# A decoder layer on eight cores: where the key weights of the cross attention are centred, and in which order

## The chip, the cores and the metric

The kernel runs on the 8 cores of one Trainium2 chip. The cores split the batch of 16 and exchange nothing. The metric is the device time of the slowest core, in microseconds; the time before is the median of 3 runs. On each core five engines run their own instruction streams: TensorE (PE in the rows) multiplies matrices, VectorE (DVE), ScalarE (ACT) and GpSimd (POOL) work element by element, SyncE (SP) mostly issues DMA transfers. They wait for each other through semaphores.

## The reference

One layer with three parts, each added to x. The part that matters here is the key projection of the cross attention.

```python
x = x + attn(_layernorm(x), ...)     # 16 heads of 128, rotary, causal, b_O
x = x + xattn(_layernorm(x), ctx_2048, ...)
x = x + ffn(_layernorm(x), ...)      # 16 experts, top 4
# in xattn, over 1500 context tokens for each batch entry:
kvx = einsum('bsi,oi->bso', cond, w_kv_x)
kx, vx = split(kvx, 2)
kx = _ln(kx.reshape(b, sc, 8, 128), kxln_w, kxln_b)   # mean off, over each head's 128
```

The mean of a head's 128 key values is linear in the context, so the kernel takes it off the weights instead: for each input row of the key weights and each head, the mean over the head's 128 columns is subtracted once ("centred weights"), and the layer norm of the keys needs only the deviation.

## The kernel before

The program has four phases: attention, cross attention's own tokens, context, experts. Within the attention phase the orders of all engines come from one table of times: every step (a name and a number) gets a time worked out from the constants `A_...` (lines 317 to 333), `attention_order()` sorts the steps, and each engine goes through the sorted list and emits its own share of each step. The numbers are a ranking only; at run time the engines wait on semaphores. SyncE's loads are ordered by `attention_loads()` in the same way.

Two streams are interleaved on TensorE in this phase. One is the attention: `project c` (12 chunks of 512 columns of the Q, K and V weights, loaded to a ring of four buffers, `w`), then for Q and K chunks `copy` (ScalarE, bias already added, into `biased`), `rotate` (rotary: one product on VectorE, two on GpSimd), `rotated` (VectorE adds them into `tok`), `turn` (TensorE transposes `tok`), `turn_read` (ScalarE), `score` and so on. The other is the context's key units: `k_project u` multiplies 125 context tokens by 512 columns of the centred key weights. It is done in three products of numbers rounded to fp32r: upper by upper, upper tokens by lower weights (what the rounding left), lower tokens by upper weights. `k_square` (ScalarE) and `k_sums` (VectorE) follow.

The key weights lie in a 128 x 2 x 1024 tile, `wk_raw` (printed `spare`), loaded in two halves from ScalarE's DMA queue. They are handled in quarters of 128 x 512 (four heads). Before, a quarter n goes through: `key_centre n` (VectorE: sum over each head, times 1/128, subtract in place), `key_hi n` (ScalarE: one rounding copy into `wk_hi`), `key_lo n` (VectorE: `wk_raw` minus `wk_hi` into `wk_lo`). `k_project 0` needs quarters 0 and 1, `k_project 2` quarters 2 and 3. Later `keys_turn` transposes the centred `wk_raw` on TensorE for the queries (L678).

The context tokens go through `ctx_hi` (ScalarE rounds 250 tokens into `cT_hi`) and `ctx_lo` (GpSimd: L187, the rest into `cT_lo`). Three staging buffers hold the raw tokens, so SyncE's load for part n + 3 waits for `ctx_lo n`, and all that stands behind it in SyncE's queue waits too. In SyncE's order the load that waits for `ctx_lo 0` stands directly ahead of the fourth chunk of weights (w3), and the one that waits for `ctx_lo 1` stands ahead of the scale vectors and the fifth chunk (for `project 4`).

On ScalarE `turn_x` is the copy of the transposed, normalised x into `a_xT`, which every `project` reads. The attention's biases are loaded as two small transfers into `a_b_raw`; VectorE rounds them (L549, L550) ahead of its first `key_centre`.

Of the kernel before, what the change touches and what calls it, by code (L numbers as in the profile page):

```python
# [8 lines left out]
F32 = mybir.dt.float32  # L9
# [15 lines left out]
KC = C // 128  # L25
# [288 lines left out]

A_VALUES = 1.27
A_CHUNK_LAGS = {"copy": 0.6, "rotate": 1.07, "rotated": 2.05, "turn": 1.62, "turn_read": 2.06}
A_HEAD_LAGS = {"score": 2.65, "mask": 3.92, "sign": 3.67, "exp": 4.82, "sum": 5.43, "weigh": 5.74, "turn_w": 5.78, "turn_w_read": 6.51, "mix": 7.48, "mix_read": 8.81, "out": 10.17, "add": 11.26}
A_UNIT_LAGS = {"k_project": 0.11, "k_square": 0.76, "k_sums": 1.75}  # L320
A_UNIT_PARTS = ((14, 0.39, 12.18), (10, 12.44, 15.89))
A_POWER_LAG = 4.41

A_CONTEXT = {"key_centre": (-5.8, -5.78, -0.8, 0.42), "key_hi": (-1.67, -0.16, 1.05, 1.59), "key_lo": (-1.81, -1.66, 1.27, 2.86)}
A_SCALES = 6.4
A_PART_LAGS = {"ctx_hi": -2.5, "ctx_lo": 0.16}
A_TURN_KEYS = {"keys_turn": 4.97, "keys_turn_read": 4.84}

A_FIRST_LOADS = {"x": -13.15, "biases": -7.48, "tables": -5.62, "vectors": 0.45, "out_bias": 0.64}
A_FIRST_WEIGHTS = (-10.29, -4.52, -2.59, -0.21)  # L330
A_KEY_LOADS = (-6.79, -4.78)
A_WEIGHT_LEAD = 3.4
# [44 lines left out]
def attention_phase(nc, k):  # L377
    order = attention_order()
    keys = KeyUnits(k)
    with ExitStack() as ctx:  # L380
        def sb(name, shape, dt=F32):
            return ctx.enter_context(nc.sbuf_tensor(f"a_{name}", shape, dt))

        def sig(name):
            return k.sig(f"a_{name}")
# [9 lines left out]
        crossed = [k.spare[1][0:T2, KC * G * D + j * CH:KC * G * D + (j + 1) * CH] for j in range(2)]  # L395
        ab, sg = sb("ab", [T2, HC, T2]), sb("sg", [T2, HC, T2])
        zT = sb("zT", [128, HC, T2])
        w_mean = sb("w_mean", [128, KC, HC])
        bo = sb("bo", [T2, C])

        loaded, x_loaded, b_loaded = k.loaded, sig("x_loaded"), k.b_loaded
# [2 lines left out]
        wo_loaded = k.wo_loaded  # L404
        pool_step = sig("pool_step")
        ident_done, b_zeroed, b_ready = sig("ident_done"), sig("b_zeroed"), k.b_ready
        wk_centred = sig("wk_centred")
        wk_turned, wk_turn_read = sig("wk_turned"), k.wk_turn_read
        normed, x_turned, x_copied = k.normed, k.x_turned, sig("x_copied")
        biased_done, cosined, crossed_done, tok_done = sig("biased_done"), sig("cosined"), sig("crossed_done"), sig("tok_done")  # L410
# [45 lines left out]
        def scalar(act):  # L456
# [3 lines left out]
            for step, n in order:  # L460
# [1 line left out]
                    act.wait_ge(x_turned, 1)  # L462
                    act.activation(xT[:], k.tp[:, 0:KC, :], ACT.Copy).then_inc(x_copied, 1)
                if step == "key_hi":
                    act.wait_ge(wk_centred, n + 1)
                    act.activation(wk_quarter(k.wk_hi, n), wk_quarter(wk_raw, n), ACT.Copy).then_inc(k.wk_hi_done, 1)
                if step == "ctx_hi":
                    keys.split_hi(act, n)
                if step == "copy":
# [39 lines left out]
        def gpsimd(pool):  # L509
# [11 lines left out]
            for step, n in order:  # L521
                if step == "ctx_lo":
                    keys.split_lo(pool, n)
                if step == "rotate":
                    i = rope_n(n)
                    if i == 0:
                        pool.wait_ge(tables_loaded, 16)
                    pool.wait_ge(biased_done, i + 1)
                    wait(pool, tok_done, i - 1)
                    src = biased[i % 2].rearrange("p (h e two) -> p h e two", h=HC, two=2)  # L530
                    dst = crossed[i % 2].rearrange("p (h e two) -> p h e two", h=HC, two=2)
                    sin = k.tables[:, T_SIN:T_SIN + D // 2].unsqueeze(1).to_broadcast([T2, HC, D // 2])
                    nsin = k.tables[:, T_SIN + D // 2:T_SIN + D].unsqueeze(1).to_broadcast([T2, HC, D // 2])
                    pool.tensor_tensor(dst[:, :, :, 0], src[:, :, :, 1], nsin, ALU.mult)
                    pool.tensor_tensor(dst[:, :, :, 1], src[:, :, :, 0], sin, ALU.mult).then_inc(crossed_done, 1)
                if step == "weigh":
                    pool.wait_ge(inverted, n + 1)
                    pool.tensor_tensor(k.sc[n % 2][:], k.sc[n % 2][:], k.sm[:, n % 2, :].unsqueeze(2).to_broadcast([T2, HC, T2]),
                                       ALU.mult).then_inc(weighed, 1)
                if step == "k_power":  # L540
                    keys.power(pool, n)

        def vector(dve):
            link = k.in_turn.on(dve)
# [1409 lines left out]
```

## Time and profile before

| what | value |
|---|---|
| median of 3 runs | 403.76 us (401.93 to 404.19) |
| the profiled execution, its own time | 402.9 us |
| its span, slowest core (core 0) | 401.1 us |
| spans of the eight cores | 395.6 to 401.1 us |
| TensorE busy | 371.6 us, 93% |
| VectorE, ScalarE, GpSimd busy | 245.6, 226.8, 141.7 us |
| DMA | 53.21 MB, mean 133 GB/s |

The span goes from the first to the last instruction of a core; the run's own time is 1.8 us above it. The share of busy time is of the whole span: TensorE's idle time lies in a few places, of which the first 40 us are one.

### The profile page before, as it was taken

The page shows a single profiled execution, that of the slowest core. Times are in us where ns is not written, and L with a number is a line of the kernel's source. Part 1 is how long each engine was busy: PE and PEld are TensorE (multiplying, and loading weights), DVE is VectorE, ACT ScalarE, POOL GpSimd, SP SyncE. Part 2 cuts the span into 40 slices and gives each one's busy share as a digit, 9 for nine tenths or more (in the row PEclk, how much of TensorE's full clock was granted, in tenths as well). Part 3 has the DMA queues.
Part 4 walks back from the last instruction along what each step waited for, and adds up shares of the span by engine and source line. Part 5 has one row for each costly group of instructions (what it writes and reads, how often), then busy time and mean ns, then how long its engine had stood idle before and what let it go on. Part 6 is the DMA issues. An engine that isn't in the chain of part 4 may idle for free.

```text
span 401.1 us, 5894 instructions; the slowest of 8 cores (395.6 to 401.1 us)
## 1 busy us (share of the span) xinstructions
PE 371.6 (93%) x2009; PEld 299.1 (75%) x2009; DVE 245.6 (61%) x564; ACT 226.8 (57%) x452; POOL 141.7 (35%) x129
## 2 busy tenths in 40 slices
PE   4697999998999998988899999998999999889997
PEld 4355766886766775677679999997999988757775
DVE  1873746653684677872554465338336475799994
ACT  1253676543757776561878567356546664546642
POOL 2232458648356453571103021003110154534430
PEclk9599999999999999998999999999999999998999
DMA  6938171650564320016586514134452038999500
GB/s 128 320 91 210 61 232 31 187 180 0 126 156 139 132 98 6 12 68 146 129 204 171 148 45 149 45 77 117 116 137 99 26 107 249 333 302 337 180 1 13
DMA packets 21133, 53.21 MB, mean 133 GB/s; under 512 B 2816, under 2 KB 7888, under 8 KB 20976
## 3 DMA queue, kind: packets, MB, share of 16 engines
q1 hardware_dynamic: 20288, 51.53, 44.4%
q10 hardware_dynamic: 816, 1.30, 1.6%
q8 instruction: 17, 0.28, 0.3%
q14 instruction: 12, 0.10, 0.1%
HBM read 52.62 MB, written 0.21 MB: 132 GB/s over the span
## 4 chain that ended last, share of the span: by engine, by line
PE 65%; DVE 16%; DMA 6%; ACT 6%; issue 4%; POOL 2%; SPq 1%; DVEq 0%; POOLq 0%; ACTq 0%
PE banks L1432 15%; PE banks L222 11%; PE banks L1410 10%; PE banks L1679 4%; PE banks L1418 4%; PE banks L634 3%; PE banks L972 3%; PE banks L1693 3%; DMA a_b_raw<-attn_b_dram 2%; DMA w<-w_dram 2%; PE banks L669 2%; ACT c_P L1248 2%; DMA inv_dev<-deviation_rows 1%; DVE c_P L1349 1%; DVE kss L206 1%
## 5 line engine op out<-in xcount | busy, mean ns | idle before, releaser
L1364 DVE TENSOR_TENSOR PT_lo<-banks,PT_hi 125x512 fp32r<-125x512 f32 x42 | 27.7, 685 | 38.0 <-ACT PT_hi L1261 37.9
L1261 ACT ACTIVATE PT_hi<-banks 125x512 fp32r<-125x512 f32 x42 | 23.8, 596 | 37.9 <-PE banks L1418 37.9
L1432 PE MATMUL banks<-PT_hi,c_c_hi 125*128 125x256 f32 (+1 forms) x144 | 44.3, 308 | 0.2 <-issue 0.2
L1432 PE MATMUL banks<-PT_lo,c_c_hi 125*128 125x256 f32 (+1 forms) x144 | 43.3, 301 | 0.0
L1432 PE MATMUL banks<-PT_hi,c_c_lo 125*128 125x256 f32 (+1 forms) x144 | 43.3, 300 | 0.0
L1320 POOL TENSOR_TENSOR c_c_lo<-sq,c_c_hi 125x768 fp32r<-125x768 f32 x8 | 14.9, 1871 | 78.3 <-ACT c_c_hi L1294 78.3
L180 ACT ACTIVATE sq<-banks 125x512 f32<-125x512 f32 x48 | 28.8, 599 | 23.0 <-PE banks L222 22.8
L206 DVE TENSOR_REDUCE kss<-sq 125x4 f32<-125x512 f32 x48 | 32.4, 681 | 14.2 <-ACT sq L180 13.9
L198 POOL TENSOR_TENSOR krs<-kss,mhalf 125x16 f32<-125x16 f32 x12 | 35.4, 2948 | 1.0
L1410 PE MATMUL banks<-cT_hi,q_hi 128*128 128x500 f32 x84 | 35.0, 416 | 0.6 <-ACT rows L237 0.6
L1410 PE MATMUL banks<-cT_hi,q_lo 128*128 128x500 f32 x84 | 33.5, 399 | 0.0
L1410 PE MATMUL banks<-cT_lo,q_hi 128*128 128x500 f32 x84 | 33.3, 396 | 0.0
L634 PE MATMUL banks<-w,a_xT 128*112 128x512 f32 x48 | 24.6, 639 | 6.1 <-DMA w<-w_dram 6.1
L1255 ACT ACTIVATE c_P<-c_P,c_rsum 128x500 f32<-128x500 f32 x42 | 28.5, 704 | 2.5 <-DVE c_rsum L1359 2.5
L1248 ACT ACTIVATE c_P<-c_P,c_ebias 128x1500 f32<-128x1500 f32 x14 | 21.7, 1549 | 13.7 <-DVE c_ebias L1355 13.7
L1418 PE MATMUL banks<-ident,c_P 128*125 128x128 f32 x168 | 24.2, 278 | 4.6 <-ACT c_P L1255 3.4
L1349 DVE CUSTOM_DVE_ANT_0 c_P<-banks,inv_dev 128x1500 f32<-128x1500 f32 x12 | 20.6, 1719 | 12.1 <-PE banks L1410 12.1
L1418 PEld LDWEIGHTS banks<-ident,c_P 128*125 128x125 f32 x168 | 22.0, 187 | 8.0 <-ACT c_P L1255 6.4
L1432 PEld LDWEIGHTS banks<-PT_hi,c_c_hi 125*128 125x128 f32 x144 | 27.2, 189 | 0.7 <-issue 0.4
L1432 PEld LDWEIGHTS banks<-PT_lo,c_c_hi 125*128 125x128 f32 x144 | 27.3, 189 | 0.5
L1432 PEld LDWEIGHTS banks<-PT_hi,c_c_lo 125*128 125x128 f32 x144 | 27.3, 189 | 0.0
L972 PE MATMUL banks<-w,b_xq 128*112 128x512 f32 x48 | 22.6, 594 | 0.7 <-ACT tok L840 0.7
(300 smaller groups left out, 929.5 us busy)
## 6 DMA issues: line engine op xcount, KB each, us to landing
w<-w_dram SPq DMA_DIRECT2D x24, 512.0 KB, 6.3
d_w_raw<-w_dram SPq DMA_DIRECT2D x8, 512.0 KB, 10.3
d_w<-w_dram SPq DMA_DIRECT2D x15, 256.0 KB, 11.1
stageT<-ctxT_dram SPq DMA_DIRECT2D x14, 250.0 KB, 6.0
sq<-ctx_dram SPq DMA_DIRECT2D x8, 375.0 KB
stageT<-proj_w_dram SPq DMA_DIRECT2D x9, 256.0 KB, 5.5
spare<-attn_wo_dram SPq DMA_DIRECT2D x4, 512.0 KB, 5.7
sq<-w_dram SPq DMA_DIRECT2D x4, 512.0 KB, 10.1
```

The lines of the kernel that those rows point to most:

```text
L180: act.activation(k.sq[u % 4], k.p_keys[u % 2][0:TT_C], ACT.Square, scale=float(D) ** -0.5).then_inc(k.k_squared, 1)
L198: pool.tensor_tensor(out, sums, half, ALU.pow).then_inc(k.k_powed, 1)
L206: dve.tensor_reduce(out, k.sq[u % 4], AX_X, ALU.add).then_inc(k.k_summed, 1)
L222: ins = pe.matmul(k.p_keys[u % 2][0:TT_C].rearrange("p g e -> p (g e)"), x[:, kc, t0:t0 + TT_C], w[:, kc, half * CH:(half + 1) * CH], star ...
L634: pe.matmul(k.pj[n % 2], xT[:, kc, :], k.w[n % NW][:, kc, :], start=kc == 0, stop=False)
L972: ins = pe.matmul(k.pj[n % 2], xq[:, X_SOURCE[kind], kc, :], k.w[(NA + n) % NW][:, kc, :], start=kc == 0, stop=kc == KC - 1)
L1248: act.activation(P[i % 2][:], P[i % 2][:], ACT.Exp, scale=SCALE, bias=ebias[:, i % 2:i % 2 + 1], accum_out=esum[:, i % 4:i % 4 + 1]).then_ ...
L1255: act.mul(at, at, rsum[:, i % 4:i % 4 + 1]).then_inc(scaled, 1)
L1364: dve.tensor_tensor(k.PT_lo[0:TT_C, at[0], at[1], :], turned_at(i, r), k.PT_hi[0:TT_C, at[0], at[1], :].bitcast(F32), ALU.subtract).then_i ...
L1410: ins = pe.matmul(scores(i)[:, t, :], x[:, kc, b, m * QR:(m + 1) * QR], c[:, kc, :], start=n == 0, stop=n == len(terms) - 1)
L1418: ins = pe.transpose(turned_at(i, r)[:, a, :], P[i % 2][:, j * TT_C:(j + 1) * TT_C], k.ident[:])
L1432: ins = pe.matmul(mixed_at(n, kc), c[:, j, kc * 128:(kc + 1) * 128], p[0:TT_C, slots(n), j, :], start=j == 0 and t == 0, stop=j == NT_C - ...
```

## The change

The mean of a quarter is still summed on VectorE, but it is multiplied by -1/128 and kept for all four quarters (`w_mean` has four places now, semaphore `wk_meant`). The raw weights are not centred first. ScalarE's rounding becomes four `Identity` activations of 128x128, each with one head's negative mean as its bias. VectorE's lower part becomes four `scalar_tensor_tensor` of 128x128, (raw + negative mean) minus upper. The raw weights are centred in place afterwards, by one GpSimd instruction for each quarter, the new step `key_even`, behind `key_lo` of that quarter; `keys_turn` waits for it. The arithmetic is the same up to rounding. The table of times has new numbers too, so steps move on all engines, and `biases` is issued earlier.

```diff
-A_CHUNK_LAGS = {"copy": 0.6, "rotate": 1.07, "rotated": 2.05, "turn": 1.62, "turn_read": 2.06}
+A_CHUNK_LAGS = {"copy": 0.82, "rotate": 1.57, "rotated": 1.79, "turn": 1.24, "turn_read": 1.87}
...
-A_FIRST_LOADS = {"x": -13.15, "biases": -7.48, "tables": -5.62, "vectors": 0.45, "out_bias": 0.64}
+A_FIRST_LOADS = {"x": -13.15, "biases": -12, "tables": -5.62, "vectors": 0.45, "out_bias": 0.64}
...
                 if step == "key_hi":
-                    act.wait_ge(wk_centred, n + 1)
-                    act.activation(wk_quarter(k.wk_hi, n), wk_quarter(wk_raw, n), ACT.Copy).then_inc(k.wk_hi_done, 1)
+                    act.wait_ge(wk_meant, n + 1)
+                    for h in range(HC):
+                        at = slice(h * D, (h + 1) * D)
+                        ins = act.activation(wk_quarter(k.wk_hi, n)[:, at], wk_quarter(wk_raw, n)[:, at], ACT.Identity,
+                                             bias=w_mean[:, n, h:h + 1])
+                    ins.then_inc(k.wk_hi_done, 1)
...
+                if step == "key_even":
+                    pool.wait_ge(k.wk_lo_done, n + 1)
+                    heads = wk_quarter(wk_raw, n).rearrange("p (h e) -> p h e", h=HC)
+                    pool.tensor_tensor(heads, heads, w_mean[:, n, :].unsqueeze(2).to_broadcast([128, HC, D]), ALU.add).then_inc(wk_centred, 1)
...
                     dve.wait_ge(wk_loaded[n // KC], 16)
-                    heads, mean = wk_quarter(wk_raw, n).rearrange("p (h e) -> p h e", h=HC), w_mean[:, n % KC, :]
-                    link(dve.tensor_reduce(mean, heads, AX_X, ALU.add))
-                    link(dve.tensor_scalar(mean, mean, 1.0 / D, None, ALU.mult))
-                    dve.tensor_tensor(heads, heads, mean.unsqueeze(2).to_broadcast([128, HC, D]),
-                                      ALU.subtract).then_inc(wk_centred, 1)
+                    mean = w_mean[:, n, :]
+                    link(dve.tensor_reduce(mean, wk_quarter(wk_raw, n).rearrange("p (h e) -> p h e", h=HC), AX_X, ALU.add))
+                    dve.tensor_scalar(mean, mean, -1.0 / D, None, ALU.mult).then_inc(wk_meant, 1)
                 if step == "key_lo":
+                    dve.wait_ge(wk_meant, n + 1)
                     dve.wait_ge(k.wk_hi_done, n + 1)
-                    dve.tensor_tensor(wk_quarter(k.wk_lo, n), wk_quarter(wk_raw, n), wk_quarter(k.wk_hi, n).bitcast(F32),
-                                      ALU.subtract).then_inc(k.wk_lo_done, 1)
+                    for h in range(HC):
+                        at = slice(h * D, (h + 1) * D)
+                        ins = dve.scalar_tensor_tensor(wk_quarter(k.wk_lo, n)[:, at], wk_quarter(wk_raw, n)[:, at], w_mean[:, n, h:h + 1],
+                                                       wk_quarter(k.wk_hi, n)[:, at].bitcast(F32), ALU.add, ALU.subtract)
+                    ins.then_inc(k.wk_lo_done, 1)
```

The tables move steps. ScalarE from its first activation on, before: `a_xT` is `turn_x`, `cT_hi` is `ctx_hi`, `wk_hi` is `key_hi`, `spare_51` is `copy`, `sq` is `k_square`, `qT` the first `turn_read`.

```order
5 L463 ACTIVATE a_xT<-banks 128x224
6 L173 ACTIVATE cT_hi<-stageT 128x2x250
7 L466 ACTIVATE wk_hi<-spare_52 128x512 x2
8 L473 ACTIVATE spare_51<-banks 112x512
9 L466 ACTIVATE wk_hi<-spare_52 128x512
10 L180 ACTIVATE sq<-banks 125x512
11 L173 ACTIVATE cT_hi<-stageT 128x2x250
12 L466 ACTIVATE wk_hi<-spare_52 128x512
13 L473 ACTIVATE spare_51<-banks 112x512
```

The same place on ScalarE in the changed kernel:

```order
5 L173 ACTIVATE cT_hi<-stageT 128x2x250
6 L468 ACTIVATE wk_hi<-spare_52,a_w_mean 128x128 x4
7 L463 ACTIVATE a_xT<-banks 128x224
8 L468 ACTIVATE wk_hi<-spare_52,a_w_mean 128x128 x8
9 L173 ACTIVATE cT_hi<-stageT 128x2x250
10 L477 ACTIVATE spare_51<-banks 112x512
11 L180 ACTIVATE sq<-banks 125x512
12 L477 ACTIVATE spare_51<-banks 112x512
13 L486 ACTIVATE qT<-banks 128x448
14 L180 ACTIVATE sq<-banks 125x512
15 L468 ACTIVATE wk_hi<-spare_52,a_w_mean 128x128 x4
```

`turn_x` now stands behind the first `ctx_hi` and the first `key_hi`, and the first `copy` stands behind three quarters of upper parts and the second `ctx_hi`; the fourth quarter stands behind the second `copy`.

GpSimd behind the layer norm's power, in the changed kernel; before, the two L187 (`ctx_lo 0` and `ctx_lo 1`) had only the four rotary products (two `rotate` steps) between them and nothing of `spare_52<-spare_52`:

```order
13 L549 TENSOR_TENSOR spare_52<-spare_52,a_w_mean 128x512
14 L187 TENSOR_TENSOR cT_lo<-stageT,cT_hi 128x2x250
15 L549 TENSOR_TENSOR spare_52<-spare_52,a_w_mean 128x512
16 L538 TENSOR_TENSOR spare_52<-spare_51,tables 112x256
17 L539 TENSOR_TENSOR spare_52<-spare_51,tables 112x256
18 L538 TENSOR_TENSOR spare_52<-spare_51,tables 112x256
19 L539 TENSOR_TENSOR spare_52<-spare_51,tables 112x256
20 L187 TENSOR_TENSOR cT_lo<-stageT,cT_hi 128x2x250
```

`key_even 0` stands ahead of `ctx_lo 0` and `key_even 1` behind it.

TensorE behind its second chunk, before (`project 1`, `k_project 1`, and then the transposes of `turn 0`), is followed by the same place in the changed kernel:

```order
12 L634 MATMUL banks<-w,a_xT 112x512 x2
13 L638 MATMUL banks<-q_lo,hot 112x512
14 L222 MATMUL banks<-wk_hi,cT_hi 125x512
15 L222 MATMUL banks<-wk_lo,cT_hi 125x512
16 L222 MATMUL banks<-wk_hi,cT_lo 125x512
17 L222 MATMUL banks<-wk_hi,cT_hi 125x512
18 L222 MATMUL banks<-wk_lo,cT_hi 125x512
19 L222 MATMUL banks<-wk_hi,cT_lo 125x512
20 L644 MATMUL banks<-ident,tok 128x112 x4
```

In the changed kernel the rows at this place are these:

```order
12 L644 MATMUL banks<-w,a_xT 112x512 x2
13 L648 MATMUL banks<-q_lo,hot 112x512
14 L654 MATMUL banks<-ident,tok 128x112 x4
15 L222 MATMUL banks<-wk_hi,cT_hi 125x512
16 L222 MATMUL banks<-wk_lo,cT_hi 125x512
17 L222 MATMUL banks<-wk_hi,cT_lo 125x512
```

`turn 0` moved ahead of `k_project 1`.

## Rows read from the trace of the kernel before

**Rows 1.** The view of the cores: span and mean granted clock.

```profile
core 0: 401.1 us, clock 0.979
core 1: 396.8 us, clock 0.983
...
core 4: 398.8 us, clock 0.978
```

**Rows 2.** The chain that ended last, in order of time: start, us, what.

```profile
2.21 9.23 DMA a_b_raw<-attn_b_dram
...
25.46 1.59 POOL cT_lo L187
...
28.00 8.54 DMA w<-w_dram
...
36.59 1.97 PE banks L634 x4
...
97.04 1.98 PE banks L669 x8
```

**Rows 3.** TensorE in order of time, core 0: start, us, line, what, count.

```profile
10.58 2.52 PE L634 MATMUL banks<-w,a_xT 128*112 128x512 f32 x4 [3.39 <-DMA w<-w_dram]
...
15.58 0.79 PE L222 MATMUL banks<-wk_hi,cT_hi 128*125 128x512 f32 x1 [2.05 <-ACT wk_hi L466]
...
19.34 3.23 PE L634 MATMUL banks<-w,a_xT 128*112 128x512 f32 x4
...
24.42 1.88 PE L634 MATMUL banks<-w,a_xT 128*112 128x512 f32 x4
...
28.16 1.88 PE L634 MATMUL banks<-w,a_xT 128*112 128x512 f32 x4
```

**Rows 4.** TensorE in order of time, core 1.

```profile
27.55 1.88 PE L634 MATMUL banks<-w,a_xT 128*112 128x512 f32 x4
...
33.08 1.88 PE L634 MATMUL banks<-w,a_xT 128*112 128x512 f32 x4
...
93.45 1.98 PE L669 MATMUL banks<-spare,a_zT 128*112 128x256 f32 x8 [0.63 <-ACT a_zT L499]
```

**Rows 5.** ScalarE in order of time, core 0.

```profile
6.10 0.36 ACT L463 ACTIVATE a_xT<-banks 128x224 f32<-128x224 f32 x1 [2.14 <-PE banks L619]
12.25 0.62 ACT L173 ACTIVATE cT_hi<-stageT 128x500 fp32r<-128x500 f32 x1 [5.80 <-DMA stageT<-ctxT_dram]
14.89 0.63 ACT L466 ACTIVATE wk_hi<-spare 128x512 fp32r<-128x512 f32 x1 [2.02 <-DVE spare L558]
...
16.95 0.58 ACT L473 ACTIVATE spare<-banks 112x512 f32<-112x512 f32 x1
...
42.54 1.23 ACT L490 ACTIVATE a_ab<-a_ab,mx 112x112 f32<-112x112 f32 x4
```

**Rows 6.** VectorE in order of time, core 0.

```profile
12.63 0.69 DVE L556 TENSOR_REDUCE a_w_mean<-spare 128x4 f32<-128x512 f32 x1
13.35 0.78 DVE L557 TENSOR_SCALAR a_w_mean<-a_w_mean 128x4 f32<-128x4 f32 x1
14.17 0.69 DVE L558 TENSOR_TENSOR spare<-spare,a_w_mean 128x512 f32<-128x512 f32 x1
...
24.68 1.33 DVE L562 TENSOR_TENSOR wk_lo<-spare,wk_hi 128x512 fp32r<-128x512 f32 x1
```

**Rows 7.** GpSimd in order of time, core 0.

```profile
12.95 1.16 POOL L187 TENSOR_TENSOR cT_lo<-stageT,cT_hi 128x500 fp32r<-128x500 f32 x1 [8.06 <-ACT cT_hi L173]
...
24.73 0.73 POOL L535 TENSOR_TENSOR spare<-spare,tables 112x256 f32<-112x256 f32 x1
25.42 1.62 POOL L187 TENSOR_TENSOR cT_lo<-stageT,cT_hi 128x500 fp32r<-128x500 f32 x1
```

**Rows 8.** The first load of key weights: its issue and its landing.

```profile
L457 ACTq DMA_DIRECT2D spare<-ctx_wk_dram x1: 645/645/645, 0.8 to 0.8; - x1
...
DMA to landing us min/median/max: 9.0/9.0/9.0
```

More of the change, by code:

```diff
@@ L312, in in_order @@
     return [(name, n) for time, name, n in sorted(steps, key=lambda step: step[0])]
-A_VALUES = 1.27
-A_CHUNK_LAGS = {"copy": 0.6, "rotate": 1.07, "rotated": 2.05, "turn": 1.62, "turn_read": 2.06}
-A_HEAD_LAGS = {"score": 2.65, "mask": 3.92, "sign": 3.67, "exp": 4.82, "sum": 5.43, "weigh": 5.74, "turn_w": 5.78, "turn_w_read": 6.51, "mix": 7.48, "mix_read": 8.81, "out": 10.17, "add": 11.26}
-A_UNIT_LAGS = {"k_project": 0.11, "k_square": 0.76, "k_sums": 1.75}
+A_VALUES = 1.26
+A_CHUNK_LAGS = {"copy": 0.82, "rotate": 1.57, "rotated": 1.79, "turn": 1.24, "turn_read": 1.87}
+A_HEAD_LAGS = {"score": 2.05, "mask": 2.81, "sign": 3.56, "exp": 4.24, "sum": 5.16, "weigh": 5.05, "turn_w": 5.69, "turn_w_read": 6.39, "mix": 7.43, "mix_read": 9.3, "out": 10.12, "add": 11.37}
+A_UNIT_LAGS = {"k_project": 0.11, "k_square": 0.76, "k_sums": 1.68}
 A_UNIT_PARTS = ((14, 0.39, 12.18), (10, 12.44, 15.89))
 A_POWER_LAG = 4.41
-A_CONTEXT = {"key_centre": (-5.8, -5.78, -0.8, 0.42), "key_hi": (-1.67, -0.16, 1.05, 1.59), "key_lo": (-1.81, -1.66, 1.27, 2.86)}
+A_CONTEXT = {"key_centre": (-8.76, -5.15, -0.78, 1.14), "key_hi": (-3.56, -2.94, -1.14, 2.01), "key_lo": (-1.7, -1.7, 1.41, 3.15), "key_even": (-0.32, 1.43, 4.05, 5.96)}
 A_SCALES = 6.4
-A_PART_LAGS = {"ctx_hi": -2.5, "ctx_lo": 0.16}
-A_TURN_KEYS = {"keys_turn": 4.97, "keys_turn_read": 4.84}
-A_FIRST_LOADS = {"x": -13.15, "biases": -7.48, "tables": -5.62, "vectors": 0.45, "out_bias": 0.64}
+A_PART_LAGS = {"ctx_hi": -3.96, "ctx_lo": 0.07}
+A_TURN_KEYS = {"keys_turn": 4.09, "keys_turn_read": 5.38}
+A_FIRST_LOADS = {"x": -13.15, "biases": -12, "tables": -5.62, "vectors": 0.45, "out_bias": 0.64}
 A_FIRST_WEIGHTS = (-10.29, -4.52, -2.59, -0.21)
@@ L397, in attention_phase @@
         zT = sb("zT", [128, HC, T2])
-        w_mean = sb("w_mean", [128, KC, HC])
+        w_mean = sb("w_mean", [128, 2 * KC, HC])
         bo = sb("bo", [T2, C])
@@ L406, in attention_phase @@
         ident_done, b_zeroed, b_ready = sig("ident_done"), sig("b_zeroed"), k.b_ready
-        wk_centred = sig("wk_centred")
+        wk_meant, wk_centred = sig("wk_meant"), sig("wk_centred")
         wk_turned, wk_turn_read = sig("wk_turned"), k.wk_turn_read
```

## The prediction

> **What bounds the kernel now.** I read the cores first, then the chain that ended last, then each engine in order of time over the first 40 us.
>
> The slowest core is core 0, 401.1 us; core 1 needs 396.8 and core 4 398.8 [rows 1]. The chain of core 0 goes in its first part through one late transfer: GpSimd's second `ctx_lo` ends at 27.05, SyncE stands behind it (it waits for it with a context load, then issues the scale vectors), the weights of `project 4` are issued at 28.00 and land 8.54 us later, and TensorE starts `project 4` at 36.59 [rows 2]. Core 1 starts the same matmuls at 33.08 [rows 4]. At the last `out` the two stand at 97.04 and 93.45, 3.59 us apart where it was 3.51 [rows 2, 4]: from `project 4` on TensorE runs through, and a delay there is carried to the end, where the spans differ by 4.3 us. So the change is worth what it moves in the start of `project 4`, on the slowest core.
>
> Two things can set that start. On core 0 it is the load. The other is TensorE's own row of work: `project 3` starts at 28.16 on core 0 [rows 3]; from it to `project 4` there are two more units and a score, 5.53 us on core 1 (27.55 to 33.08 [rows 4]), where they run without a wait, so the work would have been ready at 33.7, and 2.9 us are lost to the load.
>
> **The change part by part.** I replay core 0 with the durations of the rows.
>
> *Biases earlier.* They landed at 11.44 behind the first weights [rows 2] and held VectorE's first sum to 12.63 [rows 6]. Now they stand ahead of the weights. The key weights land at 0.75 + 9.0 = 9.8 [rows 8], so the sum can start there. Means 0 and 1 are there at 10.7 and 11.6 (0.69 and about 0.17 each, nothing on GpSimd); the 0.78 in [rows 6] is the same small instruction waiting for GpSimd's `cT_lo` [rows 7]. Four subtractions of 0.69 on VectorE go away [rows 6].
>
> *Upper parts.* One copy of 0.63 [rows 5] becomes four activations. The nearest row is four Exp with a bias, 112 wide: 1.23 [rows 5]. I take 1.3; the bounds are 1.2 and 4 x 0.63 = 2.5. The Trainium skill ("ScalarE: Activation LUTs", What ACT_TABLE_LOAD costs) gives 280 ns + 0.833 ns an element for an activation with a pointer bias and 93 ns of overlap, an estimate of 1.27 for the four; the row of Exp agrees with it.
>
> *ScalarE's order.* The first `ctx_hi` still waits for its load at 12.25 [rows 5], to 12.87; `key_hi 0` ends at 14.1; only then comes `turn_x`, which was done at 6.46 [rows 5]. `x` is there at 14.4, and `project 0` starts then, not at 10.58 [rows 3]: 3.8 us later. It takes 3 us at the low clock and ends at 17.4. `k_project 0`, at 15.58 before, starts at 17.4.
>
> *Lower parts and GpSimd.* Four `scalar_tensor_tensor` of 128x128, for one subtraction of 0.69 over 512 columns [rows 6]: a quarter of that each is the lower bound, 0.7 together, the whole of it each the upper, 2.8; I take 1.0, near the lower one, as ScalarE's short instructions in a row [rows 5] lose little to their fixed part. `key_lo 0` ends at 15.1, and `key_even 0`, priced as `cT_lo` at 1.16 (0.7 to 1.6) [rows 7], holds GpSimd to 16.3. Here the engines collide: VectorE's `key_lo 1` (upper part ready at 15.5) meets it. The rows show such pairs taking turns, not sharing: at 24.68 a subtraction of 0.68 takes 1.33 beside a rotary product, and `cT_lo` at 25.42 takes 1.62 instead of 1.16 [rows 6, 7]. So I add durations: `key_lo 1` ends between 17.2 and 18.3, `ctx_lo 0` between 17.4 and 18.3, against 14.11. The Trainium skill ("SBUF — State Buffer", SBUF: two separate sides) has this as an exclusive lock of the shared port pair in which the loser blocks; by it the sum stays as it is, while engines that shared freely would give `ctx_lo 0` at 17.4.
>
> *`k_project 0` and 1.* The third product waits for `ctx_lo 0`, so the unit ends at 19.8 (19.34 before [rows 3]). `project 1` takes 2 us if the clock is back by then, 3.3 if not (3.23 for four matmuls at the low clock, 1.88 at the high one [rows 3]): end at 21.8 to 23.1.
>
> *`turn 0`.* `key_hi 2` needs mean 2, which comes behind `key_lo 1` and may wait for `key_even 1`: 18.2 to 19.4. Then 1.3 for `key_hi 2` and 0.5 for `ctx_hi 1`, so `copy 0`, at 16.95 before [rows 5], comes at 20 to 21 and ends by 21.6. Cosine product, two products on GpSimd of 0.73 [rows 7] and the addition follow in turn: 2.2 to 2.7, `tok` at 22.8 to 24.3. And `turn 0` now stands ahead of `k_project 1`, which used to cover this. TensorE idles there for about 1.5 us (0.5 to 2.5). Then `turn 0` 0.4 and `k_project 1` 1.4: `project 2` starts at 26.1, against 24.42 [rows 3]. The fourth quarter is behind the next square on ScalarE and done just in time. `project 3` would start at 29.9 and `project 4` be ready at 35.4, 1.7 later than the 33.7 without the load.
>
> *The load on core 0.* GpSimd has both `rotate` steps ahead of `ctx_lo 1`, as before. The first starts with `copy 0` at 21.6, ends at 23.6, the second at 25.4, and `ctx_lo 1` ends at 27.0 with the collisions (25.5 to 28.2). Before: 27.05. SyncE issues the weights 0.95 later and they need 8.54: `project 4` at 36.5 (35.0 to 37.7), against 36.59. TensorE's 1.7 us of lateness lie inside the wait that is there already.
>
> *The fourth weights.* Their issue waits for `ctx_lo 0`, so it goes from about 14.6 to 18.8. They are needed at 29.9, 11.1 us later, more than the 8.54 of the later load; the cost is nothing, and 1 to 2 us if the landing takes 12.
>
> *`key_even`, later.* Four times 1.16 on GpSimd. Nothing waits long for it: two are done before `keys_turn 0`. Later steps have slightly less slack; I add 0.3 us.
>
> **Sum.** Core 0: -0.1 + 0.3 = +0.2 on 401.1. The others lose up to 1.7: core 4 comes to 400.5, just under it [rows 1]. The profiled execution's own 402.9 becomes 403.1 to 403.3; the median of the runs lies 0.86 above that execution, which gives 404.1. Noise in which core is last adds upward only, since the others close up: 404.2.
>
> **The rivals.**
> - *TensorE's row sets the pace (slower).* Its place is the first `copy` and `turn 0`. If `tok` comes at 25.5 or later, or the fourth weights land late, `project 4` is ready beyond 36.6 on core 0 and the load no longer covers it. The same late `copy` pushes `rotate` and `ctx_lo 1`, and with it the load. At 38 to 39.5 it costs 1.5 to 3 us: 405.3 to 406.8. For it: three things were put ahead of `copy 0` and it depends on collisions that I only bounded. Against: GpSimd's chain needed three steps to 27.05 before, too, and the second `copy` is hardly later. Chance 0.27.
> - *The earlier means pay (faster).* If VectorE and GpSimd interleave well and the clock is back before `project 1`, `copy 1` ends at 22.4 and `ctx_lo 1` at 25.5, so the load is issued 1.5 us earlier; if it then also lands as quickly as on core 1, where `project 4` is not held by it, TensorE's row decides, at 34 to 35. Gain 1.5 to 2.6: 401.2 to 402.3. Chance 0.20.
> - *It doesn't do anything here.* The means come earlier, but the upper parts wait for `ctx_hi` at 12.87 anyway, and the wait is only elsewhere. That is the forecast's mechanism too and gives 403.8 to 404.5.
>
> **How the numbers follow.** Forecast, hidden lateness within 1.2 us of before: chance 0.53, 403 to 405.3. The range reaches into both rivals: 401.6 to 406.6. About 0.5%, 2 us, is what a measurement can tell from no change. Faster by more: most of the second rival, 0.17. Slower by more: the upper two thirds of the first and a tail of the forecast, 0.22. Within: 0.61.
>
> **What would show it.** In the changed profile: the first mean near 9.8 us; `a_xT` at about 14; the first `project` waiting for ScalarE, not for a DMA; TensorE waiting for VectorE's `tok` ahead of `turn 0`; `project 2` at 26; the fifth weights issued at 28 and `project 4` at 36.5 on core 0 and 34.8 on core 1. I am wrong if TensorE shows a wait of over 3 us at `turn 0`, if `ctx_lo 1` ends far from 27, or if new waits between 40 and 94 us come to over 1 us.

## The result, and the profile after

The changed kernel needs 405.81 us (median of 19 runs), the kernel before, run beside it, 401.66: a ratio of 1.0112 (95% interval 1.009 to 1.0134), slower by more than the 0.5% that can be told from no change. Some executions of either kernel ran with one die at a lower clock (6 of the 19 and 3 of the 19); they are left out of the ratio and of every mean over executions below, and without them the medians are 405.6 and 401.1.

The time lies in the predicted range (401.6 to 406.6), and it is only 1.6 off the forecast of 404.2, but that closeness is luck. The forecast was a change of +0.4 us on the 403.76 of three runs; measured is +4.2 on the 401.66 of more runs. The base was 2.1 us too high, and this hid more than half of the error in the change. The rival with `turn 0` as its place is what happened. Its 405.3 to 406.8 holds the result by the same luck: as a change it had 1.5 to 3 us.

The profiled execution of the changed kernel is the fastest of its 19 (403.27 us), so the profiles show less than the whole loss: the mean span of the eight cores is 397.3 in the profile before and 400.3 in this one, 3.0 apart, where the means over many executions are 396.8 (78 executions of the kernel before, run beside the experiments) and 401.5 (13), 4.7 apart. The cores of the changed kernel:

```profile
core 0: 401.5 us, clock 0.983
core 1: 400.7 us, clock 0.979
```

Core 0, which the chain of before explained, is only 0.4 us longer. Core 1 lost 3.9 [rows 1]. The last `out` starts at 97.31 on TensorE as a mean over the eight cores, where it was 94.66: 2.65 of the 3.0 us are there before the attention ends. TensorE of core 0 in order of time answers to [rows 3]:

```profile
12.89 3.73 PE L644 MATMUL banks<-w,a_xT 128*112 128x512 f32 x4 [6.10 <-DMA w<-w_dram]
...
19.20 1.88 PE L644 MATMUL banks<-w,a_xT 128*112 128x512 f32 x4
...
25.16 0.60 PE L654 MATMUL banks<-ident,tok 112*128 112x112 f32 x4 [3.86 <-DVE tok L596]
...
28.04 2.44 PE L644 MATMUL banks<-w,a_xT 128*112 128x512 f32 x4
...
37.87 1.88 PE L644 MATMUL banks<-w,a_xT 128*112 128x512 f32 x4
```

`project 0` is 2.3 us later than before, `project 1` is not later at all (19.20 against 19.34) and runs at the high clock, and then TensorE stands for 3.86 us ahead of `turn 0`, for VectorE's `tok`. `project 4` has no wait for its load any more and starts 1.28 us later than before. Core 1, against [rows 4]:

```profile
10.90 3.01 PE L644 MATMUL banks<-w,a_xT 128*112 128x512 f32 x4 [2.85 <-ACT a_xT L463]
...
22.41 1.01 PE L654 MATMUL banks<-ident,tok 112*128 112x112 f32 x4 [4.33 <-DVE tok L596]
...
35.35 1.88 PE L644 MATMUL banks<-w,a_xT 128*112 128x512 f32 x4
...
96.43 1.98 PE L679 MATMUL banks<-spare,a_zT 128*112 128x256 f32 x8 [0.63 <-ACT a_zT L503]
```

Here `project 4` is 2.27 us later and the last `out` 2.98. So 0.7 us more is lost behind `project 4`; I can place 0.27 of it, a wait for VectorE at 71.75 that before did not have (0.25 to 0.29 on every core).

The means over the eight cores show how much was won first and then lost. `project 1` starts at 17.18 instead of 19.00 and takes 1.88 instead of 3.06, so it ends 3.0 us earlier than before. Then TensorE waits 3.95 us at `turn 0`, and `project 4` starts 1.96 later than before, at 36.22 instead of 34.26.

The chain of core 0 goes straight through the wait:

```profile
13.74 2.71 DVE wk_lo L571 x4
...
17.64 1.28 ACT wk_hi L468 x4
18.92 0.51 ACT cT_hi L173
19.43 0.49 ACT spare L477
20.05 1.32 POOL spare L538
...
22.16 2.95 DVE tok L596
25.16 0.60 PE banks L654 x4
25.77 2.48 PE banks L222 x6
28.25 2.24 PE banks L644 x4
...
32.50 1.72 PE banks L644 x4
```

The sum of two 112x512 operands into `tok` takes 2.95 us, where a VectorE subtraction of 128x512 that met GpSimd took 1.33 before [rows 6]. What GpSimd does meanwhile (start, us):

```profile
13.58 1.04 POOL L549 TENSOR_TENSOR spare<-spare,a_w_mean 128x512 f32<-128x512 f32 x1 [9.27 <-DVE wk_lo L571]
14.57 1.21 POOL L187 TENSOR_TENSOR cT_lo<-stageT,cT_hi 128x500 fp32r<-128x500 f32 x1
...
21.32 0.74 POOL L539 TENSOR_TENSOR spare<-spare,tables 112x256 f32<-112x256 f32 x1
22.02 0.74 POOL L538 TENSOR_TENSOR spare<-spare,tables 112x256 f32<-112x256 f32 x1
22.71 0.74 POOL L539 TENSOR_TENSOR spare<-spare,tables 112x256 f32<-112x256 f32 x1
23.40 1.16 POOL L187 TENSOR_TENSOR cT_lo<-stageT,cT_hi 128x500 fp32r<-128x500 f32 x1
24.52 1.49 POOL L549 TENSOR_TENSOR spare<-spare,a_w_mean 128x512 f32<-128x512 f32 x1
```

The sum is asked for at 22.16, when the second product is ready and GpSimd has just begun the third. GpSimd then runs the third, the fourth, `ctx_lo 1` and `key_even 2` back to back. The first three take what they take alone, and only the last is stretched, from 1.04 to 1.49. The sum ends at 25.10 and needs 0.69, so it got in behind the third of them. VectorE's own rows:

```profile
10.03 0.69 DVE L564 TENSOR_REDUCE a_w_mean<-spare 128x4 f32<-128x512 f32 x1
...
12.36 1.14 DVE L571 SCALAR_TENSOR_TENSOR wk_lo<-spare,a_w_mean,wk_hi 128x128 fp32r<-128x128 f32 x4 [0.65 <-ACT wk_hi L468]
13.74 2.71 DVE L571 SCALAR_TENSOR_TENSOR wk_lo<-spare,a_w_mean,wk_hi 128x128 fp32r<-128x128 f32 x4 [0.24 <-ACT wk_hi L468]
...
22.16 2.94 DVE L596 TENSOR_TENSOR tok<-tok,spare 112x512 f32<-112x512 f32 x1 [1.40 <-POOL spare L539]
```

The first lower part has GpSimd idle beside it: 1.14 for four pieces. The second lies beside `key_even 0` and `ctx_lo 0`: 2.71. Its first two pieces, shown one by one, took 1.02 and 1.24 instead of 0.35:

```profile
13.74 1.02 DVE L571 SCALAR_TENSOR_TENSOR wk_lo<-spare,a_w_mean,wk_hi 128x128 fp32r<-128x128 f32 x1 [0.24 <-ACT wk_hi L468]
14.69 1.24 DVE L571 SCALAR_TENSOR_TENSOR wk_lo<-spare,a_w_mean,wk_hi 128x128 fp32r<-128x128 f32 x1
```

The first ends at 14.76, just behind `key_even 0` (14.62), and the second at 15.93, just behind `ctx_lo 0` (15.78). So each piece got in behind one GpSimd instruction and the next piece had to wait again, while the wide sum was held over three. ScalarE, whose order was changed most:

```profile
9.36 0.62 ACT L173 ACTIVATE cT_hi<-stageT 128x500 fp32r<-128x500 f32 x1 [5.41 <-DMA stageT<-ctxT_dram]
10.96 1.28 ACT L468 ACTIVATE wk_hi<-spare,a_w_mean 128x128 fp32r<-128x128 f32 x4 [0.97 <-DVE a_w_mean L565]
12.14 0.34 ACT L463 ACTIVATE a_xT<-banks 128x224 f32<-128x224 f32 x1
...
19.34 0.57 ACT L477 ACTIVATE spare<-banks 112x512 f32<-112x512 f32 x1
```

After the wait TensorE is granted less clock. The windows of core 0 (busy us of the engines, then the granted clock):

```profile
20.00:22.00 2.00, 1.30 (x4) 0.35 (x2) 0.76 (x2) 0.98 (x2) 1.95 (x2) 1.00 0.37 149
22.00:25.00 3.00, 0.00 (x0) 0.00 (x0) 2.83 (x1) 0.00 (x0) 3.00 (x5) 1.00 0.00 0
25.00:28.00 3.00, 2.84 (x10) 2.25 (x11) 2.25 (x4) 0.55 (x1) 1.00 (x1) 0.63 0.53 99
28.00:30.00 2.00, 2.00 (x6) 0.89 (x4) 0.69 (x1) 1.72 (x5) 0.00 (x0) 0.71 1.03 212
```

It was at the high level (2.4 GHz) before the engine stood, and at 0.63 and 0.71 of it, which is partly the low one (1.2 GHz), behind it. In the chain above `k_project 1` takes 2.48, where the next unit takes 1.39, and `project 2` 2.24, where `project 3` takes 1.72: 1.6 us that come on top of the 3.86. It is much the same on the other cores. From the start of `turn 0` to that of `project 3`, waits left out, the changed kernel takes 7.2 to 8.3 us on seven cores, with a granted clock of 0.50 to 0.60 up to `project 2`, and 5.8 on core 2, which had paused for 2.56 and kept 1.00. The same work took 5.52 on core 0 before. As a mean the lower clock costs 1.8 us behind a wait of 3.95. The length of the pause alone does not say which level follows: in e3 below, cores 0 and 2 paused for 2.82 and 2.80, and `project 2` took 3.37 on the one and 1.88 on the other.

### The profile page after: what moved, and what is told of

Same layout as the page of the kernel before. It is cut to its first block, busy times and chain, and to the rows that moved or that the text cites. A ratio compares the mean times of both kernels' runs of the same rounds, so it can differ in the third digit from the quotient of the medians.

```text
span 401.5 us, 5922 instructions; the slowest of 8 cores (398.7 to 401.5 us)
## 1 busy us (share of the span) xinstructions
PE 370.5 (92%) x2009; PEld 298.7 (74%) x2009; DVE 250.6 (62%) x572; ACT 229.0 (57%) x464; POOL 145.4 (36%) x133
## 4 chain that ended last, share of the span: by engine, by line
PE 62%; DVE 17%; ACT 7%; DMA 6%; POOL 5%; issue 3%; SPq 1%; DVEq 0%; POOLq 0%; ACTq 0%
PE banks L1442 13%; PE banks L222 12%; PE banks L1420 10%; PE banks L1689 4%; PE banks L1428 4%; PE banks L644 4%; PE banks L982 3%; PE banks L1703 3%; DMA inv_dev<-deviation_rows 2%; DMA a_b_raw<-attn_b_dram 2%; DMA sq<-w_dram 2%; PE banks L679 1%; ACT c_P L1258 1%; DVE kss L206 1%; PE banks L673 1%
```

## The experiments

All ratios are to the kernel before, with 95% intervals. "out" is the start of the last `out` on TensorE as a mean over the eight cores of the profiled execution (before 94.66, after 97.31). It is of one execution each, so it shows where time goes and not precisely how much: e5 and e6 have the `out` of before and are still 0.25 and 0.45% slower. For orientation:

| kernel | median us | ratio | out |
|---|---|---|---|
| after | 405.81 | 1.0112 (1.009 to 1.0134) | 97.31 |
| e1, operations alone | 404.4 | 1.0076 (1.0044 to 1.0108) | 97.8 |
| e2, order alone | 402.05 | 1.0009 (0.9982 to 1.0036) | 94.86 |
| e3, `turn 0` behind | 403.64 | 1.0053 (1.0026 to 1.0081) | 96.83 |
| e4, GpSimd pauses | 404.88 | 1.0064 (1.003 to 1.0097) | 97.0 |
| e5, no `key_even` | 402.02 | 1.0025 (1.0003 to 1.0047) | 94.71 |
| e6, wide lower part | 402.7 | 1.0045 (1.0024 to 1.0066) | 94.54 |
| e7, `turn_x` first | 405.23 | 1.01 (1.0071 to 1.0128) | 98.62 |
| e8, late `key_even` | 406.53 | 1.0126 (1.0098 to 1.0155) | 99.39 |
| e9, new order mended, old operations | 399.55 | 0.9948 (0.9924 to 0.9973) | 93.37 |
| e10, early biases alone | 399.04 | 0.9943 (0.9917 to 0.9969) | 92.28 |
| e11, centring on VectorE | 402.01 | 1.002 (0.9993 to 1.0048) | 93.94 |
| e12, all mends | 406.08 | 1.0109 (1.0077 to 1.014) | 97.97 |

**Which half costs: operations or order?** e1 is the changed code with the old table of times:

```diff
 # the changed kernel with every A_ table of before, and
+    "key_even": (-0.32, 1.43, 4.05, 5.96)
```

> The new operations with the old tables of times (and the old place of the biases' load); only the four places of key_even on GpSimd are the changed kernel's. Theory A (the order costs: turn 0 ahead of k_project 1 waits for a rotary sum that GpSimd's queue keeps off VectorE): 0.996 to 1.003 of before, no wait of TensorE for tok of over 0.6 us. Theory B (the narrow operations and GpSimd's four additions cost): 1.007 to 1.013, as the changed kernel.

e2 is the old code with the new table:

```diff
 # the kernel before with every A_ table of the changed kernel
-A_CONTEXT = {"key_centre": ..., "key_hi": ..., "key_lo": ..., "key_even": ...}
+A_CONTEXT = {"key_centre": ..., "key_hi": ..., "key_lo": ...}
```

> The new tables of times and the early load of the biases with the old operations (centred on VectorE, one rounding copy, no key_even). Theory A: 1.006 to 1.015 of before, with a wait of TensorE for tok ahead of turn 0 of 2.5 us or more. Theory B: 0.997 to 1.003.

e1 is slower by 0.76%, e2 is not slower (1.0009). So the new operations cost in the old order too, and the whole new order costs nothing by itself (that it is a gain and a loss of the same size comes out below, in e9 and e10). In e1, on core 0, the four pieces of the second lower part run into GpSimd (the first four are done when its `key_even 0` starts at 16.55), and so do the last four:

```profile
15.34 4.45 DVE L571 SCALAR_TENSOR_TENSOR wk_lo<-spare,a_w_mean,wk_hi 128x128 fp32r<-128x128 f32 x8 [0.64 <-ACT wk_hi L468]
...
26.60 3.63 DVE L571 SCALAR_TENSOR_TENSOR wk_lo<-spare,a_w_mean,wk_hi 128x128 fp32r<-128x128 f32 x4
```

TensorE waits 2.01 us for `cT_lo` (at 19.04) and 1.84 for `wk_lo` (at 30.28) there, in places other than `turn 0`. The collisions cost wherever the order puts them.

**Is it `turn 0`?** e3 puts `turn 0` behind `k_project 1`, where it was before; e4 makes GpSimd wait for the first `tok` before it begins the second pair of products.

```diff
-... [(c + lag, name, c) for name, lag in A_CHUNK_LAGS.items()]
+... [(1.45 if (name, c) == ("turn", 0) else c + lag, name, c) for name, lag in A_CHUNK_LAGS.items()]
```

> The changed kernel with turn 0 put back behind k_project 1 on TensorE, nothing else. The rotary sum is ready at 25.1 us and project 1 ends at 21.3, so the unit (1.4 us) covers a part of the 3.9 us of wait and runs at the high clock: theory A 1.003 to 1.008 of before with a wait of about 2.4 us left. If the position of turn 0 were all of it: 1.000. If the wait only moves: 1.011.

```diff
-wait(pool, tok_done, i - 1)
+wait(pool, tok_done, max(i - 1, min(i, 1)))
```

> The changed kernel, but GpSimd waits ahead of its second rotate until VectorE's first rotary sum is done, so that GpSimd's queue is empty when the sum asks for the port. Theory A (the sum, 2.94 us instead of 0.69, is kept off by GpSimd's next three instructions): the sum takes 0.7 us, TensorE's wait at turn 0 falls from 3.9 to about 1.6 us, and the time to 1.003 to 1.007 of before. Rival (the first copy on ScalarE is late, the port is no matter): the sum still ends near 25 us and the time stays at 1.010 to 1.013.

Both mend about half (1.0053, 1.0064; the interval of e4 reaches that of the changed kernel). In e3 `k_project 1` covers only its own 1.4 us: TensorE still waits 2.82 for `tok` on core 0 (1.16 to 2.95 on the eight), and on five other cores then 1.17 to 1.88 for `wk_lo`, where the changed kernel had at most 0.50. In e4 the first sum is no longer kept off. VectorE, core 0:

```profile
20.92 0.69 DVE L596 TENSOR_TENSOR tok<-tok,spare 112x512 f32<-112x512 f32 x1 [1.39 <-POOL spare L539]
...
22.12 2.74 DVE L588 TENSOR_TENSOR tok<-spare,tables 112x512 f32<-112x512 f32 x1
24.90 1.41 DVE L596 TENSOR_TENSOR tok<-tok,spare 112x512 f32<-112x512 f32 x1
```

0.69 instead of 2.94 for the sum shows that GpSimd's queued instructions were what held it. But TensorE still waits 2.72 at `turn 0` on core 0, and 1.07 to 3.33 on the eight; I had expected 1.6. There the sum is not late by itself: `copy 0` is done only at 18.67, 0.28 before `project 1` ends, and the products and the sum come after it. So a good part of the wait at `turn 0` is the late `copy 0`, and the held sum is the other part. Besides, the next VectorE product now takes 2.74, and on five cores TensorE waits 1.43 to 1.46 for the fourth lower part. GpSimd runs the same instructions back to back; the one that is held is another.

**Which operation collides?** e5 leaves the centring of the raw weights out (the queries are then made from weights with their means); e6 leaves the mean out of the lower part, so that it is one wide subtraction again, and keeps `key_even`.

```diff
-                if step == "key_even":
-                    ...
-                    pe.wait_ge(wk_centred, KC * (n // 2 + 1))
+                    pe.wait_ge(k.wk_lo_done, KC * (n // 2 + 1))
```

> The changed kernel without GpSimd's centring of the raw weights (key_even left out, so the transposed key weights keep their means; keys_turn waits for the lower parts). Theory A (GpSimd's additions take the port from VectorE's lower parts and lengthen the queue that keeps the rotary sum off): key_lo 1 takes 2.0 us or less instead of 2.71, ctx_lo 0 ends 1 us earlier, the time is 1.002 to 1.007 of before. Theory B (narrow pieces and the late copy are all of it): 1.009 to 1.013.

```diff
-                    for h in range(HC):
-                        ins = dve.scalar_tensor_tensor(...)
+                    ins = dve.tensor_tensor(wk_quarter(k.wk_lo, n), wk_quarter(wk_raw, n), wk_quarter(k.wk_hi, n).bitcast(F32), ALU.subtract)
```

> The changed kernel with each lower part made by one subtraction of 128x512 that leaves the mean out (so the lower parts are not the reference's), all else as it is. Theory B1 (four narrow instructions each ask for the port anew and lose it more than once): key_lo 1 falls from 2.71 to 1.9 us or less and the time to 1.004 to 1.008 of before. Rival (the pieces matter little, since the rotary sum is what TensorE waits for): 1.009 to 1.013.

Without `key_even` 0.25% is left of the 1.12%, although TensorE still waits 0.28 to 2.93 us at `turn 0`, and the second lower part on core 2 takes its undisturbed time:

```profile
14.87 1.14 DVE L567 SCALAR_TENSOR_TENSOR wk_lo<-spare,a_w_mean,wk_hi 128x128 fp32r<-128x128 f32 x4 [0.24 <-ACT wk_hi L468]
```

With `key_even` but a wide lower part, 0.45% is left. VectorE of core 0 in e6:

```profile
14.65 0.96 DVE L569 TENSOR_TENSOR wk_lo<-spare,wk_hi 128x512 fp32r<-128x512 f32 x1 [0.71 <-ACT wk_hi L468]
...
22.39 2.61 DVE L586 TENSOR_TENSOR tok<-spare,tables 112x512 f32<-112x512 f32 x1
```

0.96 in one piece against 2.71 in four, where the pieces got in one by one. The four pieces are also 0.45 longer than one subtraction when nothing disturbs them, but e5 keeps them and has lost most of the cost, so that is the small part. The savings of e5 and e6 (0.87 and 0.67%) come to more than the whole 1.12%, so they are not two separate costs: most of it is the meeting of the two edits. The sum exceeds the whole only by little more than the intervals allow (each is about 0.2% either way), and the two were timed in another batch than the changed kernel.

**Does the late x matter, and does a late `key_even` help?**

```diff
-    steps = [(-3, "turn_x", 0), ...
+    steps = [(-3.7, "turn_x", 0), ...
```

> The changed kernel with ScalarE's turn_x ahead of the first ctx_hi and key_hi, nothing else. TensorE's wait for a_xT (2.8 to 4.4 us on seven cores) goes and project 0 starts when its weights land, 1 to 2 us earlier. If that start is carried on: 1.005 to 1.009 of before. Theory A (TensorE waits for tok ahead of turn 0 anyway, whose time is set by VectorE and GpSimd): the wait moves there, 1.009 to 1.013.

```diff
-"key_even": (...)
+"key_even": (3.9, 3.95, 4.05, 5.96)
```

> The changed kernel with key_even 0, 1 and 2 on GpSimd all behind ctx_lo 1, so that nothing of them meets the first three lower parts; a complete kernel. Theory A as for the run without them: 1.002 to 1.007 of before; still slower than before, as the rotary sum still meets GpSimd's rotate 1 and ctx_lo 1 and turn 0 still stands ahead of its cover. Rival (late additions meet key_lo 3 and rotated 1 instead and move the loss there): 1.009 to 1.013.

e7 (1.01) changes nothing. No core waits for `a_xT` any more, but `project 0` starts no earlier, 12.04 as a mean over the cores against 11.57 in the changed kernel: it now waits on every core for its weights, whose transfers stand behind the biases. And TensorE waits 3.55 to 4.73 us at `turn 0` (2.56 to 4.44 in the changed kernel). So the late x costs nothing that the late weights would not cost too. e8 was meant to take `key_even` out of the way and is no faster than the changed kernel (1.0126). On its core 2 three of them queue up behind `ctx_lo 1`:

```profile
25.62 1.15 POOL L187 TENSOR_TENSOR cT_lo<-stageT,cT_hi 128x500 fp32r<-128x500 f32 x1
26.74 3.48 POOL L549 TENSOR_TENSOR spare<-spare,a_w_mean 128x512 f32<-128x512 f32 x3
```

and VectorE's sum, asked for at the same time, waits for them:

```profile
25.77 3.55 DVE L596 TENSOR_TENSOR tok<-tok,spare 112x512 f32<-112x512 f32 x1 [1.41 <-POOL spare L539]
```

The fourth lower part stands behind it, and TensorE waits for that:

```profile
31.20 0.79 PE L222 MATMUL banks<-wk_lo,cT_hi 128*125 128x512 f32 x1 [3.31 <-DVE wk_lo L571]
```

**Can either design be made faster?** e9 is e2 with the edits of e3 and e7. e10 is the kernel before with one number changed:

```diff
-A_FIRST_LOADS = {"x": -13.15, "biases": -7.48, ...}
+A_FIRST_LOADS = {"x": -13.15, "biases": -12, ...}
```

> The new tables with the old operations, as in the run of the order alone, and two mends: turn 0 behind k_project 1 on TensorE, turn_x first on ScalarE. The order alone measured 1.0009 with waits of 0.4 to 3.3 us for tok ahead of turn 0. If the wait is the price of the order, it goes: 0.992 to 0.999 of before. Rival (other waits, for lower part 3 or the weights, take its place): 0.999 to 1.003.

> The kernel before with the biases' load issued earlier, nothing else. The biases held VectorE's first mean to 12.6 us on core 0 where the key weights had landed at 9.8. If the start of k_project 0 is carried to the end: 0.992 to 0.998. Rival (the first ctx_hi at 12.25 and the later load for project 4 hold the row anyway): 0.998 to 1.002.

e11 keeps the biased roundings on ScalarE but centres on VectorE, with the edits of e3 and e7; e12 is the changed kernel with the edits of e3, e4 and e7.

```diff
-                if step == "key_even": ...
...
+                    link(dve.tensor_tensor(heads, heads, w_mean[:, n, :].unsqueeze(2).to_broadcast([128, HC, D]), ALU.add))
+                    ins = dve.tensor_tensor(wk_quarter(k.wk_lo, n), wk_quarter(wk_raw, n), wk_quarter(k.wk_hi, n).bitcast(F32), ALU.subtract)
```

> The changed kernel with ScalarE's biased upper parts kept, but VectorE centres the raw weights in place behind each upper part (one 128x512 addition) and makes the lower part with one 128x512 subtraction: no key_even on GpSimd and no narrow instructions on VectorE; with the two mends of the order. A complete kernel. Theory A with B1 (the cost is GpSimd's additions and the narrow pieces that meet GpSimd): 0.994 to 1.001 of before. Rival (ScalarE's four activations and the late copy cost by themselves): 1.003 to 1.008.

> The changed kernel, its operations complete and as they are, with all three mends of the order: turn 0 behind k_project 1, turn_x first on ScalarE, GpSimd's second rotate held until the first rotary sum is done. Each one alone gave 1.0053, 1.010 and 1.0064. If they add up (gains of 0.6, 0.1 and 0.5%): 0.999 to 1.003 of before. Rival (the loss moves on to lower part 3, as in the run with the late additions): 1.004 to 1.009.

e9 and e10 beat both kernels, by 0.52 and 0.57% on before, and cannot be told from each other. So the one part of the change that pays is the early issue of the biases. TensorE on core 1 of e10, against [rows 4]:

```profile
17.66 1.88 PE L634 MATMUL banks<-w,a_xT 128*112 128x512 f32 x4
...
30.66 1.88 PE L634 MATMUL banks<-w,a_xT 128*112 128x512 f32 x4
```

`project 4` starts at 30.66 instead of 33.08. The first weights are late by the move: `project 0` starts at 11.95 as a mean over the cores, where it was 10.36. But VectorE's first sum is at 10.02 on core 1 instead of 12.51, so the waits for the upper and lower parts (0.59 to 2.40 and 0.68 to 0.97 on the cores of before) are gone, and `project 1` needs 1.88 on every core, the time at the high clock, instead of 2.37 to 3.56. On core 1 TensorE then has no wait up to `project 4`; elsewhere 1.63 for `tok` (core 4) and 1.11 to 1.34 for the weights of `project 4` (cores 0, 5 and 7) are what is left. e2 has these early biases too and came out at 1.0009, so the rest of the new order costs about 0.65%; the two edits of e9, x first and `turn 0` behind, give that back. In e2 x is released late (`project 0` at 13.03 as a mean), where `turn_x` stands behind an upper part that waits for VectorE's whole centring. e11 (1.002), between the two ranges expected of it, is 0.9% better than the changed kernel without any centring on GpSimd, but 0.7% behind e9. What differs from e9 is the four biased roundings of 1.28 for one of 0.63 and the subtraction that VectorE makes behind them; TensorE waits 1.2 to 2.3 us at `turn 0` and, on seven cores, 0.9 to 1.2 us for the fourth lower part. The two were not separated. e12 combines three edits of which two had each given back about half, and gains nothing (1.0109, outside both ranges expected). A part of the wait is still at `turn 0`, the larger part at the fourth lower part, on core 0:

```profile
23.45 0.61 PE L654 MATMUL banks<-ident,tok 112*128 112x112 f32 x4 [2.19 <-DVE tok L596]
29.78 0.79 PE L222 MATMUL banks<-wk_lo,cT_hi 128*125 128x512 f32 x1 [2.85 <-DVE wk_lo L571]
```

## Why the prediction was right or wrong

**What bounds the kernel.** That a delay at `project 4` is carried to the end held, on core 1: 2.27 late there, 2.98 at the last `out`, 3.9 in the span. That the late load of core 0 bounds the kernel did not hold. It was in one execution, on core 0 (2.73), core 4 (1.30) and core 3 (0.40), and the median of more runs (401.66) lies below that execution (402.9). I took the slowest core of one execution for the kernel's bound, when seven other cores, 2.3 to 5.5 us shorter, showed what TensorE's own row would allow. Over 78 executions of the kernel before, core 0 has a mean span of 397.2 us, the others 396.3 to 397.4, and it is the slowest core in only 12 of them.

**Biases and means.** Right: the first sum at 10.03, forecast 9.8. e10 shows that this alone is worth 0.57%, which I had only in the "earlier means pay" rival, and that it has a price that I did not name: the first weights stand behind it, and `project 0` starts 1.6 us later.

**Upper parts.** Right: 1.28 for four, forecast 1.3. The Trainium skill ("ScalarE: Activation LUTs", What ACT_TABLE_LOAD costs) gave the estimate of 1.27, and the trace agrees.

**ScalarE's order.** The direction was right, the size 2 us too large on core 0: `a_xT` at 12.14, not 14.1, since the context came at 9.36. On seven of the cores the first `project` is released by it (idle 2.85 to 4.36 us), as foreseen. That this is a loss of its own was wrong: in e7, with x early, `project 0` waits for its weights and starts no earlier. What ScalarE's order did cost is the late `copy 0`, as e4 shows.

**Lower parts.** 1.14 for four alone (forecast 1.0). Beside GpSimd I added durations, "taking turns": `key_lo 1` should end between 17.2 and 18.3, and it ended at 16.45, because it began earlier; its own 2.71 is 1.14 plus 1.57 of GpSimd's 2.25. `ctx_lo 0` ended at 15.78, not between 17.4 and 18.3: GpSimd lost next to nothing, VectorE's pieces bore it all. The Trainium skill ("SBUF — State Buffer", SBUF: two separate sides) has the loser blocked for the other's whole instruction; the pieces at 13.74 and 14.69 agree, and the sum at 22.16 was held over three.

***`turn 0`: the step that failed.*** I wrote that cosine product, two GpSimd products and addition "follow in turn: 2.2 to 2.7", and an idle time of 1.5 (0.5 to 2.5). `copy 0` came at 19.34, even earlier than forecast, and `tok` at 25.10: 5.2 us after the end of the copy (19.91). The sum was not let in behind one GpSimd instruction but behind three. e4 showed it in that place (0.69 instead of 2.94), and also that this is not the whole wait. The idle time was 3.86 on core 0 and 2.56 to 4.44 on the others; with the old operations in the same order (e2) it was 0.41 to 1.19 on five cores, none on one, and 2.74 and 3.32 on two, so that the trap is in the order, and the new operations spring it on every core. In the changed kernel it was beyond 3 us, one of the signs I had named of being wrong; `ctx_lo 1` far from 27 (24.56) was another. I had put the wait at 1.5 because I let the sum follow the products at its own length and counted no collision there.

**The clock.** Not in the sum at all. The row of before had the pattern ready (3.23 at the low clock, 1.88 at the high one [rows 3]); I used it for `project 1` and did not ask what a new pause would do. Measured: 1.6 us on core 0, 1.8 as a mean. On the other side `project 1` ran at the high clock, 1.3 us better than before on core 0, so there the clock nets to little against before. Against the forecast, which had 2 to 3.3 for `project 1` and nothing behind `turn 0`, the 1.6 is an added loss.

**The load on core 0: the second step that failed.** `ctx_lo 1` should have ended at 27.0 and the weights gone out at 28. GpSimd ran its queue without a pause, `ctx_lo 1` ended at 24.56, the weights were issued at 25.52, and nothing waited for them. That is a gain in itself, and it took away the very cover that was to hide the lateness of TensorE. Had the cover been there, `project 4` at 37.87 would still have been beyond the 36.6 that I had named as the point from which the rival decides.

**`key_even`, later.** I added 0.3; behind `project 4` 0.7 was lost on both cores that I followed. That `key_even` is waited for by nobody was right, and missed the point: it costs by being in GpSimd's queue. e5 puts this at 0.87% of the time (1.0112 to 1.0025), about 3.5 us.

**The rivals.** "TensorE's row sets the pace" was right in its place and in the late `tok` (25.10 on core 0, where it said 25.5), too small as a change (1.5 to 3 us for 4.2), and wrong in one link: `ctx_lo 1` was not pushed back. Its chance of 0.27 was too low. The observation that three things are put ahead of `copy 0` was in the text; I let a cover that one core had in one execution outweigh it.

**What stays open.** Of the 1.12%, the meeting of `key_even` and the four-piece lower part accounts for most (e5, e6), `turn 0` ahead of `k_project 1` for about half (e3), and the two overlap. The clock's fall was read from the trace and not tried apart from the waits. Of the 0.7 us behind `project 4`, 0.4 is not placed, and neither is the rest that e5 and e6 keep (0.25 and 0.45%) with an `out` as early as before.

## What to carry to other kernels

An operation moved to GpSimd to free VectorE is not free because nobody waits for its result: look at what two-input work VectorE has beside it, and count all that GpSimd has ready in its queue, not one instruction. Splitting a VectorE operation into four beside a busy GpSimd makes it wait once for each piece (here 2.71 for 1.14), so keep wide what collides with few instructions. And a stall seen on the slowest core of one execution is no cover to hide a delay in: ask on how many cores it is there.

## What the runs showed of the hardware

- How long VectorE is held by a GpSimd that has several instructions ready differs. Wide instructions with two tensor inputs got in only at the last instruction that GpSimd had ready: 2.94 for 0.69 in the changed kernel, 3.55 in e8, 2.74 in e4, 2.61 in e6, and in e5 (core 2), where one instruction less was ready, 1.83. One in e2 (core 7) got in after one of three, at 1.14. Pieces of 128x128 mostly got in behind a single instruction: 1.02 and 1.24 for 0.35 in the changed kernel, 1.13, 1.24 and 0.82 in e1, where one more, at 26.60, was held over two (2.06). The rule by which the two are let in stays open.
- A four-piece lower part (128x128 each) takes 1.14 undisturbed and up to 3.63 disturbed; in one piece of 128x512 0.69 and 0.96.
- A pause of 3.86 us on TensorE, at the high level before it, was followed by 3 us with a mean granted clock of 0.63 and 2 us with 0.71. Seven of eight cores, with pauses of 3.64 to 4.44, lost 1.7 to 2.8 us by it; core 2, with 2.56, kept the high level.
- Two small transfers issued ahead of the first weights instead of behind them landed at 8.83 (core 0 of the changed kernel) instead of 11.44 us, and the same move alone (e10) made the kernel 0.57% faster.
